# A routed-expert transformer kernel on one core: order and issuing engine of the query copies, and four more filler matmuls per segment

### What does this kernel compute?

```python
def _expert(x, Wqkv, bqkv, Wo, bo, g1, be1, W1, bf1, W2, bf2, g2, be2):
    qkv = x @ Wqkv.T + bqkv
    q, k, v = jnp.split(qkv, 3, axis=-1)          # 8 heads of 32
    attn = jax.nn.softmax(jnp.einsum('bhqd,bhkd->bhqk', q * scale, k), axis=-1)
    ctx = jnp.einsum('bhqk,bhkd->bhqd', attn, v).transpose(0, 2, 1, 3).reshape(b, s, d)
    x = _layernorm(x + ctx @ Wo.T + bo, g1, be1)
    h = jax.nn.gelu(x @ W1.T + bf1, approximate=False)
    h = jax.nn.gelu(h @ W2.T + bf2, approximate=False)
    return _layernorm(x + h, g2, be2)
```

### What was edited?

- On SyncE, in `proceed`, the 12 query copies of the next segment's first tile (`stack_q(0, ...)`) come ahead of the wait for the values and of the three transfers of the next expert's key and value weights, in segments with b = 0.
- The four copies of the high part for heads 0 to 3 of every first tile leave SyncE's queue. ScalarE issues them behind `q_high`, at the end of its `prepare`, ahead of the feed-forward layer. They count on the same semaphore.
- TensorE does two fillers ahead of the first interleaved score step of a segment's attention, and two behind it, both in bank 6.

```diff
             def stack_q(j, s):
                 ...
                     for k, part in enumerate((qhi, qhi, qlo)):
+                        if j == 0 and a < H // 4 and part is qhi:
+                            continue
                         sp.dma_start(qs[...], part[...]).then_inc(qs_in[2 * a // HG], 16)
@@ proceed, SyncE
                 stack_k(following)
+                stack_q(0, s + c)
                 if b == 0:
                     hold(sp, v_ready, (following + 1) * VU, held_sp)
                     kv_weights(e_next)
-                stack_q(0, s + c)
@@ ScalarE
+            def stack_first_high(s):
+
+                hold(a, qhi_ready, CC * (s + 1), held_a)
+                for pair in range(H // 4):
+                    for k in range(2):
+                        a.dma_start(qs[DH * k:DH * (k + 1), 0, 2 * pair:2 * pair + 2].bitcast(F32), qhi[DH * pair:DH * (pair + 1)].bitcast(F32))\
+                            .then_inc(qs_in[0], 16)
+
@@ prepare, ScalarE
                 q_high(0, s)
+                stack_first_high(s)
@@ attend, TensorE
                     if i > 0:
                         values(j, s, g, i - 1, 0, w)
+                    elif j + g == 0:
+                        fill(2)
                     step()
+                    if i + j + g == 0:
+                        fill(2)
                     scores_by_key(j, s, g, i, 2, w)
```

More of the change, by code:

```diff
@@ L1263, in expert_layers @@
         end_var, end_std, end_step, end_ready, end_out = (s.sem(n) for n in ("end_var", "end_std", "end_step", "end_ready", "end_out"))
-        held_sp, held_pool, held_v = s.sem("held_sp"), s.sem("held_pool"), s.sem("held_v")
+        held_sp, held_pool, held_v, held_a = s.sem("held_sp"), s.sem("held_pool"), s.sem("held_v"), s.sem("held_a")
         from_one = (o_done, o_read, z_read, x1_ready, xb_ready, y_ready, ctx_ready)
```

### Where does the old version spend its time?

One profiled execution on the slowest core, in us unless ns is written; L12 is line 12 of the kernel. 1 busy time (PEld: TensorE's weight loads), 2 busy tenths in 40 slices (PEclk: granted clock), 3 DMA queues, 4 the chain that ended last, 5 costly groups with the idle time before them and its releaser, 6 DMA issues. The chain is left out here.

```text
span 2302.4 us, 36074 instructions
## 1 busy us (share of the span) xinstructions
PE 2019.3 (88%) x12362; PEld 1344.3 (58%) x12363; DVE 1088.2 (47%) x2006; ACT 787.6 (34%) x1489; POOL 577.9 (25%) x595
## 2 busy tenths in 40 slices
PE   7996887799799999989999998889899999983798
PEld 4543565465556757556566675655757566652574
DVE  4433665453573454453636344264464454331734
ACT  1222421334353352433434332334353433331304
POOL 0000104213232341422324230233241422224100
PEclk9998899899899999989998889899999989775899
DMA  8000004233303104313230233321203323312001
GB/s 347 0 1 7 25 17 142 68 86 76 90 19 78 39 6 90 97 48 95 63 90 24 52 90 89 80 84 38 69 11 90 81 64 90 91 50 83 21 1 47
DMA packets 94517, 152.01 MB, mean 66 GB/s; under 512 B 19408, under 2 KB 48496, under 8 KB 92144
## 3 DMA queue, kind: packets, MB, share of 16 engines
q1 hardware_dynamic: 89360, 134.11, 21.8%
q0 software_dynamic: 4832, 14.16, 1.9%
HBM read 50.69 MB, written 29.10 MB: 35 GB/s over the span
## 5 line engine op out<-in xcount | busy, mean ns | idle before, releaser
L1540 DVE TENSOR_REDUCE moe_mx<-moe_banks 128x1 f32<-128x1024 f32 x340 | 405.8, 1219 | 285.3 <-PE moe_banks L1811 272.9
L1706 ACT ACTIVATE moe_prob<-moe_banks 128x512 f32<-128x512 f32 (+1 forms) x736 | 373.4, 531 | 341.6 <-PE moe_banks L1834 325.0
L1834 PE MATMUL moe_banks<-moe_qs,moe_ks 98*128 98x256 f32 (+1 forms) x1472 | 329.2, 327 | 54.3 <-ACT moe_prob L1706 44.9
L1834 PEld LDWEIGHTS moe_banks<-moe_qs,moe_ks 98*128 98x128 f32 x1472 | 252.8, 211 | 187.9 <-ACT moe_prob L1706 105.9
L1432 POOL TENSOR_TENSOR moe_acc<-moe_prob 128x512 f32<-128x512 f32 (+1 forms) x184 | 202.4, 1122 | 524.7 <-ACT moe_prob L1706 524.6
L1811 PE MATMUL moe_banks<-moe_ks,moe_qs 96*128 96x512 f32 x680 | 275.5, 490 | 40.3 <-DVE moe_mx L1540 20.5
L1844 PE MATMUL moe_banks<-moe_prob,moe_val 128*32 128x256 f32 (+1 forms) x2944 | 231.6, 391 | 1.3
L1811 PEld LDWEIGHTS moe_banks<-moe_ks,moe_qs 96*128 96x128 f32 x680 | 121.0, 206 | 128.9 <-DVE moe_mx L1540 49.8
L1795 PE MATMUL moe_banks<-moe_x1t,moe_w 128*128 128x256 f32 (+1 forms) x736 | 148.1, 357 | 13.7 <-ACT moe_x1t L1670 13.5
L1780 PE MATMUL moe_banks<-moe_w,moe_ht 128*128 128x256 f32 x624 | 159.5, 385 | 0.0
L1569 DVE SCALAR_TENSOR_TENSOR experts_klo<-moe_banks,moe_bk,experts_khi 128x512 fp32r<-128x512 f32 x64 | 47.8, 751 | 226.9 <-ACT experts_khi L1712 226.5
(11 more groups left out here) (402 smaller groups left out, 2567.3 us busy)
## 6 DMA issues: line engine op xcount, KB each, us to landing
moe_ks<-experts_khi SPq DMA_DIRECT2D x256, 128.0 KB
slots<-early_zeros SPq DMA_DIRECT2D x16, 1024.0 KB, 25.3
moe_ks<-experts_klo SPq DMA_DIRECT2D x128, 128.0 KB
moe_w<-in_moe_w SPq DMA_DIRECT2D x16, 1024.0 KB, 6.5
moe_qs<-moe_qhi SPq DMA_DIRECT2D x184, 64.0 KB, 2.0
moe_xq<-slots SPq DMA_DIRECT2D x23, 256.0 KB, 2.7
moe_qs<-moe_qlo SPq DMA_DIRECT2D x92, 64.0 KB, 2.0
slots<-moe_x POOLq DMA_DIRECT2D x22, 256.0 KB, 3.0
```

The lines of the kernel that those rows point to most:

```text
L1540: v.tensor_reduce(mx[:, h % 2, t:t + 1], ps[:, 2 * t:2 * t + 2, :].rearrange("p a n -> p (a n)"), AX, ALU.max)\
L1706: a.activation(prob[:, i % 2, x, :, 0:w * P], ps[:, 4 + x % 2, :].rearrange("p (c n) -> p c n", n=QB)[:, :, 0:w * P], ACT.Exp, scale=SCALE ...
L1834: mm = pe.matmul(ps[:, 4 + x % 2, c * QB:c * QB + w * P], ks[:, HG * g + x, (2 * i + c) * P:(2 * i + c + 1) * P], qs[:, j % 2, HG * g + x, ...
```

### What were the times without the change?

| | |
|---|---|
| time, median of 3 runs | 2322.55 us (2298.22 to 2337.95) |
| profiled execution, its time | 2304.03 us |
| profiled execution, its span | 2302.4 us |
| mean granted TensorE clock | 0.916 |
| TensorE matmuls busy | 2019.3 us, 88% of the span |
| VectorE, ScalarE, GpSimd busy | 47%, 34%, 25% |
| DMA queue of SyncE and ScalarE | 89360 packets, 134.11 MB |

### What was expected?

TensorE was taken as the limit in the mixture. The terms -18 - 3 + 37 + 9 + 4 - 9 gave +20 us, about 2342 us; the forecast was 2340 us, range 2294 to 2374 us.

### Did it help?

The edit cost 1.4% of the run time.

The changed kernel takes 2344.47 us (median of 4 runs, 2336.16 to 2347.99), the kernel before 2322.6 us in the same comparison. The ratio is 1.0141 with a 95% interval of 1.0083 to 1.0199: slower by about 33 us. The profiled execution, the fastest of the four, took 2336.16 us, span 2334.5 us, mean granted clock 0.925 (before 0.916); the other three had 0.916 to 0.921. A kernel that is slower at a mean clock no lower than before suggests that two things pull against each other. Ratios leave out runs more than 1.5% above the fastest of the same kernel, so that a ratio can differ a little from that of two medians.

What follows compares the result with a forecast made beforehand.

Steps and rivals of the forecast that it cites:

- The main cause: Segment ends: ScalarE's four issues come in front of the table load, 2.5 us at each of 15 ends, 37 us on TensorE's path.
- The waits for query copies: Segment ends: TensorE waits 8 times, 19.4 us in all; copies landing about 4 us earlier where b = 0 save 18 us.
- The slow clock behind ScalarE's wait: Behind TensorE's waits of about 3.4 us at segment ends: 1.7 us lost after one, 0.6 us taken as mean, 9 us.
- the fillers' term: Start of a segment's attention: 1.03 us for four fillers, 16 us in all, mostly inside waits for exponentials; 4 us cost left.
- a doubt between a better clock and hidden ScalarE time: Over the kernel: 9 us taken off the sum, left undecided between a better clock and hidden ScalarE time.

### Why the prediction came close, and where it was wrong

The forecast was about 2340 us and slightly slower; 2344.47 us were measured. The mechanism of the main cost was right, but the closeness of the number is in part luck: the clock's loss was taken too small, the fillers' gain was taken too small as well, and the two errors have opposite signs.

**The main cause was named rightly and is shown.** The kernel got slower because ScalarE issues four query copies ahead of its table load and of the first copy for the feed-forward layer, and TensorE waits for that copy at every segment end. With the four copies back on SyncE's queue, and order and fillers kept, the kernel takes 0.9913 of the time before instead of 1.0141; with eight copies on ScalarE it takes 1.0335. The wait ahead of the first feed-forward matmuls is 13.5 us with no copy on ScalarE, 56.4 us with four, 98.6 us with eight. The prediction took 37 us for this term, from SyncE's cost of an issue, 2.5 us for four at each of 15 segment ends; it measured 42.9 us, 2.9 us at each. The median of an issue on ScalarE is the 0.62 us assumed, but some take up to 1.05 us, and the four together hold the queue for 2.5 to 2.9 us. The Trainium skill, Perfetto Trace Analysis, section "DMA Instruction — HWDGE (DVE, Sync)", says that the profiled slice of an issue is the sequencer's time up to where it is free for the next instruction, not the transfer's. The trace agrees: at one segment end no ScalarE instruction runs in the 2.93 us of the four issues, and the table load starts 0.03 us behind them.

**The waits for query copies.** The prediction took off 18 us for them, and in the changed kernel none of the 19.4 us is left. With the order alone 10.8 us remain, and with order and fillers 9.5 us. So ScalarE's issues take away about half of them; part of that may be only that TensorE comes later, which no run separates. The Trainium skill, DMA: Bandwidth & Descriptors, section "Rules for kernel authors", says that spreading transfers over queues gives no bandwidth and only saves the sequencer's issue time. Here the time saved on SyncE's queue was worth no more than 9.5 us of waits, and moving the issues to ScalarE's queue cost 53 us net.

**The slow clock behind ScalarE's wait was mis-sized.** The prediction read a price of 1.7 us for a wait of this length from one stretch of the trace before, and then took 0.6 us, 9 us in all, as it thought most waits would stay short. None of the 15 did: they are 3.4 to 4.2 us long. The first feed-forward matmuls lost 24.3 us (148.1 to 172.4 us of busy time), 1.6 us at each end, with the granted clock at 0.50 over the 5 us behind one 3.67 us wait and at 0.72 behind one of 3.69 us. When the wait was filled with six more matmuls at each of 15 segment ends, ScalarE being as late as ever, the matmuls took 148.5 us and the kernel 0.9992 instead of 1.0141 of the time before. That shows that the slow clock behind the wait costs time. But the gain of 1.5% (35 us) is more than the 24 us of this layer, so it is not the price of that clock alone; where the rest of it falls isn't shown. Added up from the rows, against the kernel with the copies back on SyncE's queue, the cost is 43 us of delay and 25 us of slower matmuls (172.4 against 147.5 us), less 9.5 us of waits for query copies: 58 us, where the times say 53 us.

**The step that failed is the fillers' term.** The prediction entered them as a cost, 4 us net of waits, and took 9 us off for a doubt between a better clock and hidden ScalarE time, without a row for it. They are a gain: taking them out of the changed kernel made it 1.0282 (1.0197 to 1.0368) instead of 1.0141 of the time before, 33 us slower; alone on the kernel before they give 0.9963 (0.9938 to 0.9988), and on top of the new order 0.9913 against 0.9987. Even their price was misread: four matmul records of 1.03 us are two fillers, as each leaves two records, so the four are 2.06 us a segment and 33 us in all, not 16. In the one segment looked at, nearly all of that lies where TensorE would stand anyway, behind ScalarE's table load: the stretch between the scores around them grew by 0.23 us. And what they prevent is large. In that segment, before the change, a 1.16 us wait there was followed by ten microseconds at a granted clock of 0.50 and ten at 0.59; with the fillers the same stretches run at 1.00. Over the 22 us from the first exponentials of 15 segment starts the mean granted clock is 0.79 in the kernel before and 0.93 with the four fillers alone added to it; in the changed kernel it is 0.95, and 0.67 when they are taken out. How much of this comes through the short wait and how much through longer waits near it isn't shown. The scores by key take 329.2 us before and 323.9 us with the fillers alone, for the same 1472 records.

**Net.** In parts of the time before, fillers and order together measured -0.9% and ScalarE's issues on top of them +2.3%, which makes the +1.4% of the whole change. In the prediction's sum, costs of 50 us stood against 30 us taken off; measured in those two steps, the +33 us is +53 us against -20 us. The fillers measured 0.4% alone, 0.7% with the new order and 1.4% with ScalarE's issues, but these differences are within the intervals, so it isn't shown that they give more in one kernel than in another. The separate effect of the order on the time, 0.9987 (0.9941 to 1.0032), stays open.

### What carries over to other kernels?

An engine's queue is free for DMA issues only if nothing behind them is awaited: look at the instruction that follows on that engine and at who waits for it, before looking at the engine's busy share (34% here). Price a wait of TensorE twice, once for its length and once for the matmuls that follow it at the lower clock. A filler matmul is to be judged by the wait it lies in and by the clock of the stretch behind it, here some twenty microseconds, not by its own duration.

### What did the runs show of the hardware that was not expected?

- A 1.16 us wait of TensorE, with a 0.44 us one just ahead of it, was followed by about twenty microseconds of granted clock 0.50 (1007.8 to 1028.3 us of the trace before), though TensorE was 97% busy from 1010 to 1030 us. The clock did not come back as soon as the engine was busy again. The same trace has four waits of 1.15 to 1.36 us for the first exponentials; the mean clock of the 22 us from those exponentials was 0.53, 0.53 and 0.61 at three of them and 0.84 at the fourth, so the price varies.
- A wait of 3.4 to 4.2 us didn't always cost the clock. Two waits of 3.63 us were followed by 9.97 and 9.89 us for the first layer's 32 matmuls, while one of 3.72 us was followed by 7.14 us, the full-speed time:

```profile
489.62 7.14 PE L1806 MATMUL moe_banks<-moe_x1t,moe_w 128*128 128x256 f32 x32 [3.72 <-ACT moe_x1t L1680]
...
905.38 9.97 PE L1806 MATMUL moe_banks<-moe_x1t,moe_w 128*128 128x256 f32 x32 [3.63 <-ACT moe_x1t L1680]
```

- ScalarE and SyncE issued at the same time without slowing SyncE visibly. While ScalarE issued its four copies from 1427.00 to 1429.93 us, SyncE issued eight key copies in 6.11 us; before the change eight of them took 6.36 us at that place with nothing issued on ScalarE:

```profile
1401.94 6.36 SPq L1326 DMA_DIRECT2D moe_ks<-experts_khi  x8
```

```profile
1424.11 6.11 SPq L1328 DMA_DIRECT2D moe_ks<-experts_khi  x8
```
